# One schedule for all engines from the last token embedding to the third half-expert, in an audio tower with a mixture of 64 experts

### What does this kernel compute?

```python
h = tokens(x, W, b)                                     # 64 clips x 375 frames -> 46 tokens of 128 a clip
h = h + attention(layernorm(h), w_qkv, w_out, b_out)    # 8 heads of 16
# the expert layer, on layernorm(h):
logits = x @ router_w + router_b
top_w, top_idx = top_k(softmax(logits), 42)             # 42 of 64 experts a token
comb = zeros(N, E); comb[n, top_idx] = softmax(top_w)
hid = gelu(einsum('td,edh->teh', x, w1) + b1)           # 64 experts, 256 hidden columns
y = einsum('teh,ehd->ted', hid, w2) + b2
out = h + einsum('ted,te->td', y, comb)
```

### What was edited?

Nothing is computed differently. On TensorE the first products of the first two half-experts and of the third (`first_up(k)`, k counts the blocks from 0 to 17) and the second products of the first two (`early_down(half, block)`) are put between the calls of the last attention and routing work. First products stay in banks 6 and 7. The six products with the second biases are separate calls (`second_biases(block)`), each with its own wait. ScalarE and VectorE get the matching GELU, rounding, multiplication and remainder calls in an order of their own, and the semaphore counts follow that order (`MULS`, `HIGHS`, `LOWS`, `DOWNS`). Some calls of the last attention and routing work change places; on GpSimd the split of the second expert's weights is put last. The writes of the routing weights to DRAM no longer wait for the last residual. From the fourth half on the loop is the one of before. In the diff, helpers that only move or lose an argument, and further swaps of calls, are left out.

```diff
-        COMBINED = {(0, 1): GROUPS - 2, (1, 1): GROUPS - 1}
+        MULS = [(0, 0), (1, 0), (0, 1), (1, 1), (2, 0), (0, 2), (1, 2), (2, 1), (2, 2)]
+        HIGHS = [(0, 0), (0, 1), (1, 0), (1, 1), (2, 0), (0, 2), (1, 2), (2, 1), (2, 2)]
+        LOWS = [(0, 0), (0, 1), (1, 0), (1, 1), (0, 2), (1, 2), (2, 0), (2, 1), (2, 2)]
+        DOWNS = [(0, 0), (1, 0), (1, 1), (0, 1), (0, 2), (1, 2)]
+        DOWN_LAST = [(0, 1), (1, 1), (1, 3), (0, 2), (0, 4), (1, 5)]
+        UP_BANKS = [6, 7, 6, 7, 6, 7, 6, 7, 6, 7, 6, 7]
+        def up_bank(n, t):
+            return UP_BANKS[n * NB + t] if isinstance(n, int) and n < 2 else 6 + t % 2
+        def gelus_for_bank(k, bank):
+            return max([m + 1 for m in range(k) if UP_BANKS[m] == bank], default=0)
...
                 sp.wait_ge(r_s["ct"], -(-(s + n) // GN))
+                sp.dma_start(comb_dram[:, s:s + n], combT[:, s:s + n]).then_inc(s_dram[c], 16)
+                sp.wait_ge(s_dram[c], 16)
                 if c == 0:
                     sp.wait_ge(at_s["res"], QUADS)
-                sp.dma_start(comb_dram[:, s:s + n], combT[:, s:s + n]).then_inc(s_dram[c], 16)
-                sp.wait_ge(s_dram[c], 16)
                 for e in range(2):
                     sp.dma_start(cbuf[:, e, s:s + n], comb_dram[e:e + 1, s:s + n].to_broadcast([P, n])).then_inc(c_first[e][c], 16)
-            with sp.Fori(0, EX2) as i:
+            for slot in range(2):
+                sp.wait_ge(w_split, slot + 1)
+                weights(2 + slot, slot)
+                sp.wait_ge(mul_done, 2 * 2 * NG if slot else 1 + max(MULS.index((n, c)) for n in range(2) for c in range(NG)))
+                combine(2 + slot, slot)
...
+            def first_up(k):
+                n, t = divmod(k, NB)
+                s, m = blocks[t]
+                bank = up_bank(n, t)
+                if k == 0:
+                    pe.wait_ge(w_split, 1)
+                if n == 0:
+                    pe.wait_ge(r_s["xl"], -(-(s + m) // GN))
+                if n == 2:
+                    pe.wait_ge(w_split, 2)
+                    pe.wait_ge(gelu_done, k - 1)
+                elif gelus_for_bank(k, bank):
+                    pe.wait_ge(gelu_done, gelus_for_bank(k, bank))
+                elif bank < 2:
+                    pe.wait_ge(at_s["sub"], QUADS)
+                elif bank == 3:
+                    pe.wait_ge(at_s["res"], QUADS)
+                else:
+                    pe.wait_ge(at_s["pt"], QUADS)
+                up_block(bank, t, n // 2, n % 2)
+            def up_block(bank, t, slot, j):
+                s, n = blocks[t]
+                cols = slice(j * P, (j + 1) * P)
+                o = ps[:, bank, 0:n]
+                pe.matmul(o, w_hi[:, slot, cols], x_lo[:, s:s + n], start=True, stop=False)
+                pe.matmul(o, w_lo[:, slot, cols], x_hi[:, s:s + n], start=False, stop=False)
+                pe.matmul(o, w_hi[:, slot, cols], x_hi[:, s:s + n], start=False, stop=True).then_inc(up_done, 1)
+            def second_biases(t):
+                s, n = blocks[t]
+                pe.wait_ge(r_s["ct"], max(-(-(s + n) // GN), {2: GROUPS - 2, 4: GROUPS - 1, 5: GROUPS}.get(t, 0)))
+                if gelus_for_bank(len(UP_BANKS), t):
+                    pe.wait_ge(gelu_done, gelus_for_bank(len(UP_BANKS), t))
+                elif t < 2:
+                    pe.wait_ge(at_s["sub"], QUADS)
+                elif t == 3:
+                    pe.wait_ge(at_s["res"], QUADS)
+                pe.matmul(ps[:, t, 0:n], b2_sb[:, :], combT[:, s:s + n], start=True, stop=False, skip_group_check=True)
+            def down_block(t, slot, j, gs, last):
+                s, n = blocks[t]
+                cols = slice(H + j * P, H + (j + 1) * P)
+                o = ps[:, t, 0:n]
+                pe.matmul(o, w_hi[:, slot, cols], g_lo[:, gs, s:s + n], start=False, stop=False, skip_group_check=True)
+                pe.matmul(o, w_lo[:, slot, cols], g_hi[:, gs, s:s + n], start=False, stop=False, skip_group_check=True)
+                return pe.matmul(o, w_hi[:, slot, cols], g_hi[:, gs, s:s + n], start=False, stop=last, skip_group_check=True)
+            def early_down(n, t):
+                pe.wait_ge(lo_done, LOWS.index((n, t // 2)) + 1)
+                mm = down_block(t, 0, n, n, False)
+                if (n, t) in DOWN_LAST:
+                    mm.then_inc(down_done, 1)
             Z = GROUPS - 1
             queries_keys(QUADS - 3)
+            values_in(QUADS - 3)
             first_centre(Z)
             second_centre(Z - 2)
-            values_in(QUADS - 3)
             variance(Z, ln, LN_BANK, sq)
             scores(QUADS - 3)
             flip(QUADS - 4)
...
             spread(Z, ln, LN_BANK, diag)
             weigh(QUADS - 4)
             queries_keys(QUADS - 2)
+            second_spread(Z - 2)
             project_out(QUADS - 4)
-            second_spread(Z - 2)
             queries_keys(QUADS - 1)
             scores(QUADS - 2)
             values_in(QUADS - 2)
+            logits(Z - 2)
             flip(QUADS - 3)
             values_in(QUADS - 1)
             scores(QUADS - 1)
-            logits(Z - 2)
+            combine(Z - 4)
             weigh(QUADS - 3)
+            project_out(QUADS - 3)
             flip(QUADS - 2)
-            project_out(QUADS - 3)
-            combine(Z - 4)
+            second_centre(Z - 1)
+            second_biases(0)
             weigh(QUADS - 2)
-            second_centre(Z - 1)
+            second_variance(Z - 1)
             flip(QUADS - 1)
             project_out(QUADS - 2)
-            second_variance(Z - 1)
+            second_biases(1)
             weigh(QUADS - 1)
+            first_up(0)
+            second_spread(Z - 1)
             project_out(QUADS - 1)
-            second_spread(Z - 1)
+            first_up(1)
+            logits(Z - 1)
             second_centre(Z)
-            logits(Z - 1)
+            first_up(2)
             second_variance(Z)
+            first_up(3)
+            second_spread(Z)
             combine(Z - 3)
-            second_spread(Z)
+            logits(Z)
             combine(Z - 2)
-            logits(Z)
...
+            first_up(4)
+            combine(Z - 1)
+            first_up(5)
+            early_down(0, 0)
+            second_biases(4)
+            second_biases(3)
+            first_up(6)
+            first_up(7)
+            first_up(8)
+            combine(Z)
+            first_up(9)
+            early_down(0, 1)
+            second_biases(5)
+            first_up(10)
+            second_biases(2)
+            first_up(11)
+            first_up(12)
+            early_down(0, 3)
+            first_up(13)
+            early_down(1, 0)
+            first_up(14)
+            first_up(15)
+            early_down(1, 2)
+            early_down(1, 1)
+            early_down(1, 3)
+            first_up(16)
+            early_down(0, 2)
+            first_up(17)
+            early_down(0, 5)
+            early_down(0, 4)
+            early_down(1, 4)
+            early_down(1, 5)
...
-            for n in range(2, 5):
+            for n in range(3, 5):
                 step(n, n % 4)
...
+            def first_gelu(k):
+                n, t = divmod(k, NB)
+                if n == 2:
+                    act.wait_ge(lo_done, LOWS.index((0, t // 2)) + 1)
+                act.wait_ge(b1_ready, n // 2 + 1)
+                gelu(n, t, n % 2, n)
+            def early_high(n, c):
+                s, m = chunks[c]
+                act.wait_ge(mul_done, MULS.index((n, c)) + 1)
+                if n == 2:
+                    act.wait_ge(down_done, DOWNS.index((0, c)) + 1)
+                act.activation(g_hi[:, n % 2, s:s + m], gbuf[:, n % 2, s:s + m], ACT.Copy).then_inc(hi_done, 1)
...
             flipped(QUADS - 1)
             mixed(QUADS - 1)
-            combine(Z - 4)
+            first_gelu(0)
+            first_gelu(1)
             second_square(Z)
+            probabilities(Z - 1)
+            first_gelu(2)
+            first_gelu(3)
+            gates(Z - 1)
             high_part(Z - 1)
-            probabilities(Z - 1)
-            gates(Z - 1)
             combine(Z - 3)
             high_part(Z)
+            early_high(0, 0)
+            combine(Z - 2)
             probabilities(Z)
-            combine(Z - 2)
+            combine(Z - 1)
             gates(Z)
...
-            act.wait_ge(b1_ready, 1)
-            for n in range(2):
-                for t in range(NB):
-                    gelu(n, t, n, n)
-                    if (n, t) in COMBINED:
-                        combine(COMBINED[n, t])
-            for c in range(NG):
-                high(c, c, 0, False)
-            for c in range(NG - 1):
-                high(NG + c, c, 1, False)
-            step(2, 0, False, False)
-            step(3, 1, False, False)
+            first_gelu(4)
+            first_gelu(5)
+            first_gelu(6)
+            first_gelu(7)
+            combine(Z)
+            first_gelu(8)
+            first_gelu(9)
```

(153 more changed lines are left out.)

68 lines of the change are left out of this document (28 added, 40 removed).

### What does the profiler show before the change?

How to read it: one execution, slowest core, us unless ns; L and a number is a source line. 1 busy time by engine, 2 the same in 40 slices (tenths; PEclk the granted TensorE clock), 3 DMA queues, 4 the chain that set the end, 5 groups by cost and what they waited for, 6 DMA issues and landing times.

```text
span 1260.1 us, 21774 instructions
## 1 busy us (share of the span) xinstructions
PE 1229.8 (98%) x6812; PEld 1038.7 (82%) x6812; DVE 1090.2 (87%) x1420; ACT 952.4 (76%) x1453; POOL 209.2 (17%) x264
## 2 busy tenths in 40 slices
PE   6999998899999999999999999999999999999998
PEld 6888885588888888888888888888888888888886
DVE  3457768799999999999999999999999999999997
ACT  3456556588888888888888888888888888888886
POOL 2345556011111111111111111111111111111110
PEclk8999999899999999999999999999999999999999
DMA  8322100333333333333333333333333333333331
GB/s 197 87 66 69 42 1 24 107 113 113 112 112 112 112 112 112 112 112 112 112 112 112 112 112 112 112 112 112 112 112 112 112 112 112 112 112 112 112 104 48
DMA packets 44992, 129.72 MB, mean 103 GB/s; under 512 B 4960, under 2 KB 32928, under 8 KB 36896
## 3 DMA queue, kind: packets, MB, share of 16 engines
q1 hardware_dynamic: 44708, 128.52, 31.5%
q10 hardware_dynamic: 252, 0.77, 0.3%
HBM read 127.01 MB, written 2.26 MB: 103 GB/s over the span
## 4 chain that ended last, share of the span: by engine, by line
PE 90%; DVE 5%; DMA 1%; issue 1%; ACT 1%; POOL 1%; SPq 0%; DVEq 0%; ACTq 0%; POOLq 0%
PE ps L791 13%; PE ps L792 13%; PE ps L790 13%; PE ps L803 13%; PE ps L801 13%; PE ps L802 13%; PE ps L531 1%; PE ps L515 1%; PE ps L533 1%; PE ps L532 1%; PE ps L539 1%; PE ps L628 1%; PE ps L546 1%; PE ps L616 1%; DVE cbuf L1128 1%
## 5 line engine op out<-in xcount | busy, mean ns | idle before, releaser
L1035 ACT ACTIVATE gbuf<-ps,b_col 128x512 f32<-128x512 f32 (+1 forms) x768 | 510.8, 665 | 188.8 <-PE ps L792 188.5
L1280 DVE TENSOR_TENSOR gbuf<-gbuf,cbuf 128x1024 f32<-128x1024 f32 (+1 forms) x384 | 454.0, 1182 | 76.0 <-ACT gbuf L1035 59.2
L1287 DVE TENSOR_TENSOR parts_lo<-gbuf,parts_hi 128x1024 fp32r<-128x1024 f32 (+1 forms) x384 | 476.4, 1241 | 6.0 <-ACT parts_hi L1044 6.0
L1044 ACT ACTIVATE parts_hi<-gbuf 128x1024 fp32r<-128x1024 f32 (+1 forms) x384 | 390.0, 1016 | 5.4 <-DVE gbuf L1280 5.4
L790 PE MATMUL ps<-x_lo,w_hi 128*128 128x512 f32 (+1 forms) x768 | 293.5, 382 | 2.5 <-ACT gbuf L1035 2.3
L792 PE MATMUL ps<-x_hi,w_hi 128*128 128x512 f32 (+1 forms) x768 | 295.0, 384 | 0.0
L791 PE MATMUL ps<-x_hi,w_lo 128*128 128x512 f32 (+1 forms) x768 | 295.0, 384 | 0.0
L801 PE MATMUL ps<-parts_lo,w_hi 128*128 128x512 f32 (+1 forms) x768 | 293.6, 382 | 1.3 <-DVE parts_lo L1287 1.2
L803 PE MATMUL ps<-parts_hi,w_hi 128*128 128x512 f32 (+1 forms) x768 | 293.9, 383 | 0.0
L802 PE MATMUL ps<-parts_hi,w_lo 128*128 128x512 f32 (+1 forms) x768 | 292.8, 381 | 0.0
L790 PEld LDWEIGHTS ps<-x_lo,w_hi 128*128 128x128 f32 x768 | 144.8, 189 | 30.0 <-ACT gbuf L1035 4.5
(11 more groups left out here) (140 smaller groups left out, 840.4 us busy)
## 6 DMA issues: line engine op xcount, KB each, us to landing
cbuf<-comb_scratch SPq DMA_DIRECT2D x62, 1472.0 KB, 6.4
w_raw<-in_L_ffn_w SPq DMA_DIRECT2D x128, 128.0 KB, 5.9
gbuf<-in_x SPq DMA_DIRECT2D x30, 256.0 KB
gbuf<-in_x SPq DMA_DIRECT2D x30, 112.0 KB
cbuf<-comb_scratch SPq DMA_DIRECT2D x4, 512.0 KB, 4.5
out_y<-cbuf SPq DMA_DIRECT2D x5, 256.0 KB, 2.8
W_raw<-in_L_tok_W SPq DMA_DIRECT2D x1, 1024.0 KB, 5.5
cbuf<-comb_scratch SPq DMA_DIRECT2D x2, 448.0 KB, 4.3
```

Source lines behind the costliest of these rows:

```text
L1035: act.activation(gbuf[:, gs, s:s + m], ps[:, 6 + t % 2, 0:m], ACT.Gelu, bias=b1_col[:, b, :]).then_inc(gelu_done, 1)
L1044: act.activation(g_hi[:, gs, s:s + n], gbuf[:, gs, s:s + n], ACT.Copy).then_inc(hi_done, 1)
L1280: dve.tensor_tensor(gbuf[:, gs, s:s + n], gbuf[:, gs, s:s + n], cbuf[:, cs, s:s + n], ALU.mult).then_inc(mul_done, 1)
L1287: dve.tensor_tensor(g_lo[:, gs, s:s + n], gbuf[:, gs, s:s + n], g_hi[:, gs, s:s + n].bitcast(F32), ALU.subtract).then_inc(lo_done, 1)
```

### What were the times without the change?

| what | before |
|---|---|
| time, median of 3 runs | 1262.46 us (1261.2 to 1263.03) |
| the profiled execution: its time, its span | 1261.96 us, 1260.1 us |
| busy, share of the span: TensorE, VectorE, ScalarE, GpSimd | 98%, 87%, 76%, 17% |
| mean granted TensorE clock | 0.989 |
| granted clock by 10 us, from 200 us to 260 us | 1.00, 0.73, 0.58, 0.83, 1.00, 1.00 |
| TensorE busy in the same stretches | 8.54, 6.78, 7.49, 9.32, 9.50, 9.94 us |
| VectorE busy in the same stretches | 8.74, 6.96, 8.78, 4.71, 7.06, 9.10 us |
| ScalarE busy in the same stretches | 7.64, 4.37, 5.21, 7.82, 4.79, 7.87 us |

### What did the forecast say?

TensorE bounds the kernel from about 250 us, ScalarE the stretch before: gates at 232 us plus 15.8 us, then about 1.9 us, start the fourth half about 250 us, 8 us earlier. Predicted 1254 us, range 1249.5 to 1259.5.

### Faster or slower?

New time over old: 0.9954, so close to no change.

The changed kernel took 1256.17 us (median of 5, 1255.61 to 1257.13), the kernel before 1262.31 us (median of 5): a ratio of 0.9954, 95% interval 0.9943 to 0.9964, faster by about 6 us. The profiled executions are 1261.96 us (span 1260.1) and 1257.13 us (span 1255.3); the second is the slowest of its five, so the traces show 4.8 us of the 6.

What follows compares the result with a forecast made beforehand.

Steps and rivals of the forecast that it cites:

- the start of the fourth half-expert decides: Loop unchanged, so what counts is when it reaches the fourth half: about 250 us instead of 258, 8 us earlier.
- the loop gives nothing back: From the fourth half on: removed idle time can't return later, as the loop's VectorE and ScalarE have slack.
- the last gates slip by 3.5 us: Before the last routing: gates slip to 232 us through one VectorE multiplication, one remainder, and 1.28 us table loads on ScalarE.
- ScalarE becomes the limit, at about 248 us: After the last gates: table load, twelve GELUs, a copy and six roundings, 15.8 us, up to the last needed rounding.
- the fourth half begins at about 250 us: Behind ScalarE's last needed rounding: a remainder and one down block, about 1.9 us, then the fourth half, 8 us earlier.
- the last routing weights are copied earlier: On ScalarE: the copy, at 237.22 us behind GELUs in the kernel before, comes earlier; no size given.
- early products at a low clock could delay the last routing by 15 us: Early products and GELUs stand before the last group's squares, spreads and gates: about 1266 us; chance of slower 0.06.
- what creeps: TensorE ahead of the third half waits or creeps: granted clock 0.73, 0.58 and 0.83 from 210 to 240 us.

### Why was the prediction right on the time and wrong on the limit?

The main cause of the 6 us is that TensorE does more of its products ahead of its restart (its first product behind the GELUs that follow the last gates), in an order in which little else holds it from there on. From the restart to the fourth half-expert it took 18.7 us instead of 27.6. Of the 8.9 us between, 6.7 are products that now stand ahead of the restart: four of the six bias products (3.2 us), and four first products and one down product (about 3.5 us, fifteen passes of 0.23 us). The rest, about 2 us, is fewer passes at the lower clock and shorter waits, which the traces don't split further. The restart itself came 4.0 us later, which leaves the 4.8 us of the traces. The other part, read from the traces and not from a run of its own, is VectorE's order: in the kernel before, the end was held by the copy of the last routing weights (237.32 us), their transfers (6.4 us) and six VectorE operations behind them (6.7 us), up to a down product at 250.85 us. In the changed kernel VectorE had other products and remainders meanwhile and waited for no transfer.

With the six bias products put back into one piece behind the restart, and the first down product, which needs its bias product, behind them, the changed kernel took 1262.04 us, all of the gain gone. TensorE then took 24.7 us from the restart to the fourth half, with 0.4 us of marked waiting: 3.2 us more of bias products, 0.7 us of the down product, and about 1.8 us of passes at the lower clock. Moving bias products is a cause only together with the rest. With them dealt out alone in the old order the kernel took 1267.70 us, 5.7 us more than before. With the early GELUs, the first products that they set free and the first vector work put back, the changed kernel took 1263.28 us. How the 6 us would split between the parts can't be told, as putting back either of these two takes away all of it.

**That the start of the fourth half-expert decides, and that the loop gives nothing back: right.** It moved from 258.16 to 253.32 us, and the rest took 1001.94 and 1001.98 us. The forecast had it move from about 258 to about 250.

**That the last gates slip by 3.5 us: right in mechanism, 4.0 us measured** (228.56 to 232.57 us). In the trace about 1.4 us of it is the exponential of the last group but one, which began at 219.82 instead of 218.43 us behind a table load, 1.2 us the multiplication and 1.2 us the remainder ahead of the last routing. The Trainium skill, on the page "ScalarE: Activation LUTs", section "Table sets: the hidden batching unit", advises to batch calls by table set, and counts a load for each switch. The trace agrees that each switch brings a load, four more of 1.28 us each. Putting the GELUs back behind the last exponential, which the advice would ask for, came with 7 us more, not less, though that run also put back four first products and the first vector work. And the slip was not worth its length: with the multiplication and the remainder put back behind the routing the gates came 1.7 us earlier, and the kernel took 1258.00 us, no faster.

**That ScalarE becomes the limit, at about 248 us, and the fourth half begins at about 250 us: the step that failed.** The forecast summed ScalarE's table load, GELUs, copy and roundings from the last gates on, as if it never waited, and left out TensorE's own work behind its restart. From 234.61 us TensorE had twelve first products, eleven down products, two bias products and the last transposes to do, 18.7 us, and it did them with 0.16 us of marked waiting, up to 253.32 us. ScalarE's last needed rounding ended at 250.43 us, 2.4 us after the forecast, since it waited for first products and multiplications in between. So the fourth half began 3.3 us later than forecast, and the traces show 4.8 us of the predicted 8. The two limits lie close together all the same: the two remainders that the last down products need ended at 250.71 and 251.71 us, and TensorE came to those products at 250.78 and 252.10. With VectorE's remainders where they are, less work on TensorE could have gained only about 0.4 us more, by an estimate from these rows (the last remainder at 251.71 us and two down products of 0.6 us, against 253.32).

**That the last routing weights are copied earlier: wrong, and without consequence.** They were copied at 237.73 us instead of 237.22, as the transposes stand behind nine passes (three first products) and the slipped gates. But VectorE waited 1.4 us for those weights' transfers before (and 0.6 us for earlier ones) and not at all after, since in the new order it has other multiplications and remainders to do meanwhile. What took the transfers out of the way is that order, not an earlier copy.

**That early products at a low clock could delay the last routing by 15 us, for about 1266 us: it did not happen to the changed kernel,** but dealing out the bias products in the old order is a case of it ahead of the GELUs: two of them took 2.07 us each at a granted clock of 0.51, and the kernel 1267.70 us.

**The clock,** which the forecast counted among what creeps, is not the gain by itself: with spare products that kept it at 1.00 from 230 us on, the kernel before took 1261.59 us, the same within 0.1%, as the routing weights and VectorE still held its end. In the changed order it counts: with the bias products in one piece, nine passes behind the restart came 0.43 us apart, and the lower clock is about 1.8 of the 6.0 us that TensorE then took longer.

### What carries over to other kernels?

Where one engine's order is rearranged, add up every engine's remaining work from the moment it is released, TensorE's included, and take the latest end, not the engine that looks new. A short set-up product costs its length where its engine is the limit, and little is gained by moving it into an earlier wait where another chain holds the end; so undo such a move in the new order and make it alone in the old one before crediting it. If the tail behind a marker is constant to 0.1 us, compare traces by the marker's time: it says where they part, though each is one execution.

### What did the runs show of the hardware that was not expected?

A busy TensorE can stay at the lower clock. In the old order with dealt-out bias products it was busy for all of 230 to 240 us and was granted 0.51, the level of 1.2 GHz, and passes came to 0.23 us apart only from about 244 us. The Trainium skill, on the page "TensorE: Matmul & The Clock Gate", section "Wait — 56ns, not 53.3ns?", gives 426.7 ns from start to start for 512 columns at the lower level and 215.7 ns at the higher. These traces show 0.43 us, which agrees, and 0.23 us, a little more.

The grant was also not the same for the same TensorE work. The changed kernel, and the kernel that had its bias products both early and in one piece, issue the same TensorE instructions up to the first product of block 5, which ends at about 230 us. Its last two passes, of 384 columns, came 0.18 us apart in the one (the higher level) and 0.32 us apart in the other (the lower). The stretches from 220 to 230 and from 230 to 240 us were granted 0.66 and 1.00 in the one, 0.51 and 0.81 in the other, whose timeline runs 1.2 us earlier and which lacks one down product ahead of the restart. Over ten executions of the second kernel the mean clock of the span went from 0.987 to 0.994 and the time from 1263.28 to 1260.94 us. What decides between them these runs don't show.
